# Window-attention masks: from two matmuls per tile to two ScalarE writes into PSUM

**Profiler page.** One profiled execution on the slowest core, in us unless ns is written; L12 is line 12 of the kernel. 1 busy time (PEld: TensorE's weight loads), 2 busy tenths in 40 slices (PEclk: granted clock), 3 DMA queues, 4 the chain that ended last, 5 costly groups with the idle time before them and its releaser, 6 DMA issues.

```text
span 925.6 us, 19122 instructions
## 1 busy us (share of the span) xinstructions
PE 850.6 (92%) x6683; PEld 598.8 (65%) x6683; DVE 724.3 (78%) x2116; ACT 559.1 (60%) x1105; POOL 116.5 (13%) x132
## 2 busy tenths in 40 slices
PE   3577999999999999999999999999999999999964
PEld 2554676667765776677666666766677667766553
DVE  3337888888887888788888888878888888887962
ACT  2564656667575666757585666757666675655442
POOL 0110000111111111111211111111101111101012
PEclk9789999999999999999999999999999999999997
DMA  9100000000000000000000000000000000000000
GB/s 263 32 23 22 2 23 2 23 2 13 23 12 26 12 24 12 25 2 12 23 12 25 12 24 1 13 24 13 23 13 24 13 23 1 13 23 12 2 12 23
DMA packets 18755, 20.45 MB, mean 22 GB/s; under 512 B 1888, under 2 KB 13024, under 8 KB 18528
## 3 DMA queue, kind: packets, MB, share of 16 engines
q1 hardware_dynamic: 17936, 19.10, 6.6%
q10 hardware_dynamic: 720, 0.02, 0.0%
HBM read 6.79 MB, written 4.19 MB: 12 GB/s over the span
## 4 chain that ended last, share of the span: by engine, by line
PE 55%; DVE 25%; ACT 9%; issue 9%; DMA 1%; DVEq 0%; POOL 0%; SPq 0%; ACTq 0%; POOLq 0%
PE ps L408 13%; PE ps L357 10%; PE ps L384 5%; DVE P L710 4%; DVE m_half L647 4%; PE ps L297 4%; ACT t L508 3%; PE ps L367 3%; PE ps L290 3%; PE ps L369 3%; PE ps L368 3%; ACT P_hi L500 3%; DVE d_half L666 2%; PE ps L390 2%; PE ps L314 2%
## 5 line engine op out<-in xcount | busy, mean ns | idle before, releaser
L408 PEld LDWEIGHTS ps<-fold_vo,U 128*128 128x128 f32 x2048 | 239.1, 193 | 9.5 <-issue 4.9
L408 PE MATMUL ps<-fold_vo,U 128*128 128x128 f32 x2048 | 241.5, 277 | 3.7 <-ACT U L521 2.2
L500 ACT ACTIVATE P_hi<-P 128x1024 f16<-128x1024 f32 x64 | 67.7, 1057 | 200.1 <-DVE P L710 200.1
L521 ACT ACTIVATE U<-ps 128x512 f32<-128x512 f32 x256 | 132.2, 603 | 73.2 <-PE ps L390 73.2
L508 ACT ACTIVATE t<-ps 128x512 f32<-128x512 f32 x256 | 145.0, 602 | 9.6 <-PE ps L369 1.4
L647 DVE TRANSPOSE_TENSOR_REDUCE m_half<-ps 128x16 f32<-128x512 f32 x128 | 89.6, 710 | 71.9 <-PE ps L357 65.3
L357 PE MATMUL ps<-t,zT 128*32 128x512 f32 x1024 | 124.8, 606 | 0.0
L721 DVE TENSOR_TENSOR P_lo<-P,P_hi 128x1024 f16<-128x1024 f32 x64 | 78.0, 1219 | 39.7 <-ACT P_hi L500 39.7
L367 PE MATMUL ps<-zT_hi,fold_qk_lo 128*128 128x512 f32 x256 | 101.4, 396 | 0.0
L369 PE MATMUL ps<-zT_hi,fold_qk_hi 128*128 128x512 f32 x256 | 100.7, 393 | 0.0
L368 PE MATMUL ps<-zT_lo,fold_qk_hi 128*128 128x512 f32 x256 | 100.0, 391 | 0.0
(11 more groups left out here) (95 smaller groups left out, 1205.6 us busy)
## 6 DMA issues: line engine op xcount, KB each, us to landing
z_own<-z_parts SPq DMA_DIRECT2D x16, 256.0 KB, 2.4
out_dram<-x SPq DMA_DIRECT2D x16, 256.0 KB, 2.3
z_prev<-z_parts SPq DMA_DIRECT2D x16, 192.0 KB, 2.5
t<-in_L_attn_W_qkv_dram SPq DMA_DIRECT2D x1, 1536.0 KB, 8.3
z_prev<-z_parts SPq DMA_DIRECT2D x16, 48.0 KB, 2.1
x<-in_L_attn_x_dram SPq DMA_DIRECT2D x2, 256.0 KB, 6.0
t<-in_L_attn_W_out_dram SPq DMA_DIRECT2D x1, 512.0 KB, 10.1
cst<-in_constants_dram SPq DMA_DIRECT2D x1, 280.0 KB, 5.0
```

The lines of the kernel that those rows point to most:

```text
L408: op = mm(work(q, "out")[:, 0:128], U[:, h, :, :].rearrange("p b q -> p (b q)"), fold_vo[:, h, :], start=(h == 0), stop=(h == HEADS - 1))
L500: act.activation(P_hi[:, :, :], P[q % 2][:, :, :], ACT.Copy).then_inc(s_phi, 1)
L521: act.activation(U[:, :, b, :], prod(b).rearrange("p (h q) -> p h q", q=WINDOW), ACT.Copy).then_inc(s_uev, 1)
```

**Timings so far.**

| | before |
|---|---|
| time, median of 3 | 928.14 us (927.3 to 928.68) |
| profiled execution: time | 927.41 us |
| profiled execution: span | 925.6 us |
| PE (TensorE matmul) busy | 850.6 us, 92% |
| DVE (VectorE) busy | 724.3 us, 78% |
| ACT (ScalarE) busy | 559.1 us, 60% |
| POOL (GpSimd) busy | 116.5 us, 13% |
| chain that ended last, by engine | PE 55%, DVE 25%, ACT 9%, issue 9% |
| mean granted TensorE clock | 0.979 |

**Computes.**

```python
x = x + 0.5 * ffn(layernorm(x), W_r, W_k, W_v, mu_r, mu_k)
x = x + attn(layernorm(x), gamma, W_qkv, W_gates, b_gates, W_out)
x = x + 0.5 * ffn(layernorm(x), W_r, W_k, W_v, mu_r, mu_k)

# attn: blocks of 32 queries; each sees its own block and the one before
scores = einsum('bhnqd,bhnkd->bhnqk', qb, kctx) * 64 ** -0.5
diff = 32 + arange(32)[:, None] - arange(64)[None]
mask = (diff >= 0) & (diff <= 32) & key_exists    # the first block has none before it
attn = softmax(where(mask, scores, -1e9))
out = einsum('bhnqk,bhnkd->bhnqd', attn, vctx) * sigmoid(gates)
y = out @ W_out
# ffn: xr, xk = mixes of x and the token before; sigmoid(xr W_r) * (relu(xk W_k)**2 W_v)
```

**Change tried.** After the two exponentials of a tile, ScalarE waits for them to be complete and copies the mask of the next tile into the two banks S; TensorE waits for that (s_mask) and adds the scores. The two mask matmuls are left for the first tile alone. The mask for this comes in a new part of the constants, laid out keys by queries and broadcast over the heads.

```diff
+    j, q = p[:, None] % 32, np.arange(32)[None]
+    after = p[:, None] >= 32
+    for k, half in enumerate((j <= q, j >= q, j <= q, (j >= q) & after)):
+        c[:, C_KEYS + 32 * k:C_KEYS + 32 * k + 32] = np.where(half, 0.0, NEG)
...
+        keys_seen = cst[:, C_KEYS:C_KEYS + 128].rearrange("p (f i q) -> p f i q", f=2, i=2)
...
-                    if not (s == -1 and q == 3):
-                        pe.wait_ge(s_exp, 2 * quad)
-                    for i in range(2):
-                        rows = slice(32 * i, 32 * i + 32)
-                        every_head = eye_bf[rows, :].unsqueeze(1).to_broadcast([32, HEADS, 32])
-                        mm(S[:, i, :], mask_bf[rows, int(nq % 2 == 0), :], every_head, start=True, stop=False,
-                           skip_group_check=True)
+                    if (s, q) == (-1, 3):
+                        for i in range(2):
+                            rows = slice(32 * i, 32 * i + 32)
+                            every_head = eye_bf[rows, :].unsqueeze(1).to_broadcast([32, HEADS, 32])
+                            mm(S[:, i, :], mask_bf[rows, int(nq % 2 == 0), :], every_head, start=True, stop=False,
+                               skip_group_check=True)
+                    else:
+
+                        pe.wait_ge(s_mask, quad)
...
                             act.activation(P[(q + 1) % 2][:, i, :], S[:, i, :], ACT.Exp).then_inc(s_exp, 1)
+                        if scored(s, q + 1):
+                            act.wait_ge(s_exp, 2 * quad + 4)
+                            for i in range(2):
+                                op = act.activation(S[:, i, :].rearrange("p (h n) -> p h n", n=WINDOW),
+                                                    keys_seen[:, 1 - q % 2, i, :].unsqueeze(1).to_broadcast(
+                                                        [128, HEADS, WINDOW]), ACT.Copy)
+                            op.then_inc(s_mask, 1)
```

More of the change, by code:

```diff
@@ L16 @@
 NEG = -1e30
-C_IDENT, C_EYE, C_MASK, C_BLOCK, C_SEL, C_END = 0, 128, 160, 416, 544, 560
+C_IDENT, C_EYE, C_MASK, C_BLOCK, C_SEL, C_KEYS, C_END = 0, 128, 160, 416, 544, 560, 688
 WORK = [(0, "F"), (0, "out"), (0, "v1"), (0, "k2"),
@@ L136, in macaron @@
         s_fold, s_foldhi, s_foldlo, s_foldvo = (sem(n) for n in ("s_fold", "s_foldhi", "s_foldlo", "s_foldvo"))
-        s_scores, s_shiftrows, s_shift, s_exp = (sem(n) for n in ("s_scores", "s_shiftrows", "s_shift", "s_exp"))
+        s_scores, s_shiftrows, s_shift, s_exp, s_mask = (
+            sem(n) for n in ("s_scores", "s_shiftrows", "s_shift", "s_exp", "s_mask"))
         s_frows, s_factor, s_pn, s_phi, s_plo = (sem(n) for n in ("s_frows", "s_factor", "s_pn", "s_phi", "s_plo"))
```

**Estimate beforehand.** It took VectorE to bound the second tile's handover to the third, then TensorE, entered through ScalarE's evictions. About 0.95 us lost per group, some 15 in all, trimmed to 12, gave 940 us, 8 chances in 10 between 930 and 949.

**Effect.** Run time went up by 1.4%.

| | before | after |
|---|---|---|
| time, median of 4 runs each | 927.95 us (927.3 to 928.68) | 942.12 us (938.3 to 943.07) |
| ratio after / before | | 1.0145, 95% interval 1.0115 to 1.0175 |
| profiled execution: time, span | 927.41, 925.6 us | 942.81, 941.0 us |
| PE busy | 850.6 us (92%) | 837.9 us (89%) |
| DVE busy | 724.3 us (78%) | 714.5 us (76%) |

A forecast was written before the change was run, and what follows sets the result against it.

The forecast's parts named there:

- Third tile: Third tile of a group: evictions already back to back, products about 1.15 us later, less 0.32: 0.85 us lost.
- First tile: First tile of a group: products at about 508.75 us instead of 508.17, so 0.25 us lost net.
- Fourth tile: Fourth tile of a group: a little more TensorE work ahead of its products, estimated gain 0.15 us.
- Second tile: Second tile of a group: it is VectorE's and gains nothing.
- The sum: All tiles together: about 0.95 us lost per group, some 15 over 16 groups, reduced to about 12 us.
- The other side: Writes shorter, hidden while TensorE computes folded queries; three tiles of four keep 0.32 us: 913 us, chance 0.13.

**Why the prediction was right.**

**The main cause.** ScalarE's two mask writes (1.12 us) stand between the exponentials and the four evictions of folded queries that free the products' banks, and so the value products start later: by 1.19 us in the third tile of a group, 0.59 in the first, 0.20 in the fourth. Moving the same writes behind those evictions took the time from 1.0145 to 1.0016 times the kernel before (0.9999 to 1.0033), and the third tile's step from 13.45 to 12.38 us. That shows the place to be the cause, and neither ScalarE's added 58 us of busy time nor the handover to the scores. Behind the evictions the writes cost 0.10 us a group in the steps (51.62 us against 51.52 with neither writes nor mask matmuls). Whole executions of these two differed by more (932.05 against 923.25 us), and what the rest is was not shown.

**Third tile, forecast 0.85 us lost: right.** Its step, from the start of one P_hi (ScalarE's copy of the probabilities) to that of the next, grew from 12.59 to 13.45 us, 0.86. With the mask matmuls put back beside the writes it was 13.77; so the writes cost 1.18 and the matmuls return 0.32.

**First tile, forecast 0.25 us lost net: 0.18.** The evictions, which before had been spread over 2.52 us at TensorE's pace, now run back to back in 2.04, and the products came 0.59 us later, about as forecast (0.58 before the matmuls are taken off). But the writes cost only 0.50 us of the step: with the matmuls put back beside them it was 13.35 us against 12.85 in the kernel before. There VectorE's small operation m_parts, in its work on the score maxima, had taken 0.27 us, held up by the square that GpSimd takes for the feed-forward layer; with the scores later it took 0.17.

**Fourth tile, forecast a gain of 0.15 us: 0.13.** The step went from 13.19 to 13.06 us. The writes still delayed the products, by 0.20, and cost the step 0.19, because TensorE's work ahead of the products hid only a part of them; the matmuls return 0.32.

**Second tile, forecast no change: 13.51 and 13.52 us.** It stayed so in every kernel, with or without matmuls and writes; its time is VectorE's statistics and sums.

**The sum: right a group, and close in all partly by luck.** Forecast 0.95 us a group, measured 0.92 inside the loop. From 16 times that, some 15 us, the forecast took off 3 because the first and last groups would lose a little less and evictions might catch up, and came to 12. That step was wrong: the two groups ahead of the kernel's loop, which runs ten, and the four behind it lost 8.8 us and not 5.5 (six times 0.92). Mostly it is the steps out of their first and fourth tiles that grew by more, by up to 0.97 and 0.75 us; the cause was not tested. Without the stalls at the loop's back edge the steps grew by 18.0 us in the profiled executions, and by 17.7 in a second profile of the kernel after. The median moved by 14.2, to 942.12 us where 940 was forecast. In the profiled executions two terms that the forecast did not have stand between: the kernel before lost 6.95 us in four such stalls and the kernel after none, and the kernel after came to its first P_hi 3.65 us later. The second profile of the kernel after had one stall, of 4.56 us, and its first P_hi at 87.53 instead of 89.72 us. So both terms vary from one execution to the next, and that 12 and 14.2 lie so close is in part luck.

**The other side was priced too favourably.** The forecast put the case that ScalarE's writes stay hidden at 913 us, with 0.32 us kept in three tiles of four. With matmuls and writes both left out, only the third and the fourth tile gained 0.32; the first stayed at 12.86 against 12.85, because there VectorE's m_parts waited for GpSimd's square (0.59 us instead of 0.27). That kernel took 0.9899 times the kernel before, about 9 us less and not 15. What failed there is the assumption that the matmuls set the time of the first tile when nothing else changes. With the writes ahead of the evictions they do: putting the matmuls back then took that step from 13.03 to 13.35 us.

**What to carry to other kernels.**

Before work is moved to an engine that is busy 60% of the time, look at what stands behind the new place in that engine's order: here 0.32 us of TensorE's time was bought with 1.12 us ahead of four evictions that TensorE was already waiting for, and the same writes behind those evictions cost 0.10 us a group. Read the price tile by tile, since the four tiles of a group were bound by different engines and the same change cost 0.18, 0.01, 0.86 and -0.13 us in the first to the fourth. Do not take the groups outside a loop to lose what those inside it lose: here they lost more. A period inside the loop, measured from one instruction to its next, shows hundredths of a microsecond where whole executions scatter by several.

**What the runs showed of the hardware that was not expected.**

**Stalls at a loop's back edge come and go.** TensorE's loop jumps back four times in an execution. In some turns the step across them was 1.5 to 4.6 us longer, and TensorE stood still with no wait that the profile names. In six profiles the instruction queue moved 27 packets plus exactly 9 for each stalled turn: 27 with none (the kernel after), 36 with one (the kernel after, a second time), 45 with two (the writes moved behind the evictions), 63 with four (the kernel before; matmuls and writes together; neither of them). The Trainium skill's page "Runtime: NRT & Kernel Launch", section "Instruction fetch mechanics", says that a taken branch whose target isn't in the fetched window waits for a transfer of that code. The packet counts agree for the stalled turns; why the same kernel stalls in one turn and not in another, and whether kernels differ in this, stays open.

**The same small operation, 0.175 or 0.59 us.** VectorE's m_parts, with both inputs in SBUF, ended some 0.02 us after GpSimd's square when the two met. With the mask matmuls left out and no writes, the scores came 0.32 us earlier, m_parts took 0.32 us longer than in the kernel before (0.59 and 0.27), and the speed-up was gone.

**TensorE's clock in the start.** The windows from 76 to 80 us of the kernel before, and then of the kernel after (stretch; length; busy us and count of PE, PEld, DVE, ACT, POOL; granted clock; DMA share; GB/s):

```profile
76.00:80.00 4.00, 4.00 (x20) 3.04 (x20) 3.76 (x11) 3.54 (x7) 0.00 (x0) 1.00 0.38 127
```

```profile
76.00:80.00 4.00, 3.30 (x8) 2.62 (x9) 3.97 (x7) 2.44 (x5) 0.00 (x0) 0.50 0.06 22
```

Both had TensorE mostly idle from 60 to 68 us and the clock at 0.50 (1.2 GHz) from 68 to 72. Before was back at 1.00 (2.4 GHz) from 76 us, after only past 80; a matmul of folded queries took 0.63 us meanwhile instead of 0.39. The second profile of the kernel after had 1.00 in this window and its first P_hi 2.2 us earlier than the first profile, so the clock of the start differs between executions of one kernel.
